# Four layers on one core: next image's query ahead, x loaded ahead, single places for weight products, dynamic products over 1024 pixels

**Profile.** The page is one execution under the profiler, slowest core; times in us unless marked ns, Lnnn a source line. Parts: engine busy times, 40 slices in busy tenths (PEclk is TensorE's granted clock), DMA queues, the critical chain, the costliest instruction groups (busy, mean ns, idle before and its releaser), DMA issues.

```text
span 5133.3 us, 53915 instructions
## 1 busy us (share of the span) xinstructions
PE 3638.0 (71%) x20052; PEld 2004.3 (39%) x20052; DVE 3661.7 (71%) x4996; ACT 1755.8 (34%) x2417; POOL 356.5 (7%) x245
## 2 busy tenths in 40 slices
PE   5566676877767687677868767676876778687543
PEld 2232334434343444434344343434434343344332
DVE  5278786867878686786868678686867868687732
ACT  1233333333333433333343243334334333433410
POOL 0000000100000000000000000000000000000001
PEclk9778798988989798888989889898988989899776
DMA  9324345364544536455353644535364453646563
GB/s 421 117 54 88 101 106 147 82 165 122 132 125 98 151 85 166 122 122 134 90 158 88 165 123 116 136 85 165 90 165 122 114 138 82 167 91 157 131 157 91
DMA packets 648677, 663.34 MB, mean 129 GB/s; under 512 B 467872, under 2 KB 549792, under 8 KB 644448
## 3 DMA queue, kind: packets, MB, share of 16 engines
q1 hardware_dynamic: 644432, 652.45, 49.1%
q0 software_dynamic: 3984, 7.45, 0.5%
HBM read 280.10 MB, written 275.78 MB: 108 GB/s over the span
## 4 chain that ended last, share of the span: by engine, by line
PE 29%; DVE 25%; SPq 15%; ACT 12%; DMA 9%; issue 8%; POOL 2%; DVEq 0%; ACTq 0%; POOLq 0%
PE ps L572 8%; SPq L518 5%; DVE work L962 5%; DVE work L953 4%; SPq L457 3%; SPq L470 3%; DMA near<-img_dram 3%; PE ps L707 3%; PE ps L784 3%; DVE spread L1247 3%; DVE partial L1236 3%; DMA x<-x_in 3%; PE ps L759 2%; PE ps L637 2%; SPq L489 2%
## 5 line engine op out<-in xcount | busy, mean ns | idle before, releaser
L759 PE MATMUL ps<-spread,cst 128*128 128x448 f32 x576 | 341.5, 680 | 435.1 <-DVE spread L1236 302.4
L1247 DVE TENSOR_TENSOR spread<-spread,partial 128x1344 f32<-128x1344 f32 x384 | 598.3, 1558 | 13.3
L1236 DVE TENSOR_TENSOR partial<-haty,hatx 128x1344 f32<-128x1344 f32 x384 | 596.5, 1553 | 5.0
L637 PE MATMUL ps<-work,w2x 128*128 128x512 f32 x1152 | 536.8, 606 | 75.1 <-DVE work L953 64.0
L1236 DVE TENSOR_TENSOR spread<-haty,hatx 128x1344 f32<-128x1344 f32 x288 | 445.5, 1556 | 194.6 <-ACT qx L1408 64.1
L1490 ACT ACTIVATE partial<-spread 128x128 f32<-128x128 f32 x288 | 124.2, 431 | 1097.7 <-PE ps L761 1069.3
L795 PE MATMUL ps<-samp,wout 128*128 128x256 f32 x1024 | 278.0, 420 | 226.4 <-ACT samp L1506 220.6
L953 DVE SCALAR_TENSOR_TENSOR work<-ps,cols,qx 128x512 f32<-128x512 f32 x576 | 405.4, 746 | 15.3 <-PE ps L637 5.5
L784 PE MATMUL ps<-band,near 128*16 128x96 f32 (+1 forms) x8192 | 277.4, 300 | 123.5 <-DMA near<-img_dram 108.9
L572 PE MATMUL ps<-xp,wts 128*128 128x512 f32 x640 | 327.7, 664 | 41.3 <-ACT work L1417 28.5
L637 PEld LDWEIGHTS ps<-work,w2x 128*128 128x128 f32 x1152 | 205.9, 189 | 385.4 <-DVE work L953 234.4
(11 more groups left out here) (254 smaller groups left out, 5785.1 us busy)
## 6 DMA issues: line engine op xcount, KB each, us to landing
band<-taps_dram SPq DMA_DIRECT2D x512, 384.0 KB
taps_dram<-partial SPq DMA_DIRECT2D x1280, 48.0 KB
work<-xp SPq DMA_DIRECT2D x128, 396.0 KB, 6.7
near<-img_dram SPq DMA_DIRECT2D x256, 128.0 KB
qx<-xp SPq DMA_DIRECT2D x64, 396.0 KB, 5.4
img_dram<-band SPq DMA_DIRECT2D x6, 4096.0 KB, 42.8
taps_dram<-band SPq DMA_DIRECT2D x6, 4096.0 KB, 87.1
om_now<-om SPq DMA_DIRECT2D x32, 576.0 KB, 4.9
```

The lines of the kernel that those rows point to most:

```text
L637: pe.matmul(bank(4 + i % 4), w2x[:, half, tap, :], tr[:, h * HALF:(h + 1) * HALF], start=True, stop=True).then_inc(s_w, 1)
L759: pe.matmul(bank(1, inner), ident, parts[:, 1, :], start=True, stop=False)
L1236: return build(vec.tensor_tensor(o, haty[:, :, 3 * i:3 * i + 3, :].rearrange("p e j a -> p j e a"), cells, ALU.mult))
L1247: done = build(vec.tensor_tensor(total, total, spare, ALU.add))
```

**Timings so far.**

- median of 3 runs: 5145.61 us (5139.66 to 5161.02)
- profiled execution, its own time: 5135.12 us
- its span, first to last instruction: 5133.3 us
- TensorE matmul busy: 3638.0 us (71%)
- TensorE weight load busy: 2004.3 us (39%)
- VectorE busy: 3661.7 us (71%)
- ScalarE busy: 1755.8 us (34%)
- GpSimd busy: 356.5 us (7%)
- mean granted TensorE clock: 0.854 of full speed

**Task.**

```
x = x + L0(gn(x))   # q = W x + b; softmax(q q^T) q, over channels
x = x + L1(gn(x))   # "dynamic" 3x3: per-pixel kernels made from t = relu(gn(W1 x)), applied to xv = Wv x
x = x + L2(gn(x))   # depthwise 3x3, bn, relu, prune; pointwise, bn, relu, prune
x = x + L3(gn(x))   # deformable sampling (DCNv3): xproj, offsets and mask from a depthwise branch,
                    # 9 taps x 16 groups bilinear samples per pixel, output projection
```

**Modification.**

1. The next image's q, its transposes and its scores leave `side` on TensorE and ScalarE and go into `first`, so they stand beside the mask softmax, the sign and the hats of the image before. TensorE's group sums in `first` now wait until all eight tiles of offsets and mask have left PSUM. On ScalarE the copies of the transposed q stand between the sign and the hats.
2. SP loads the next x right after the replicated copies of the fourth layer, ahead of the projected image. The statistics on VectorE move with it, ahead of the layer norm's centering.
3. Every product and every addition of a weights row has a place of its own. All tables are new.
4. In the dynamic product VectorE handles both halves of a tap in one instruction of 1024 pixels, out of two PSUM banks; TensorE waits once per tap.

```diff
-BUILD_AT = [(-27.568, -18.088), (-3.65, 0.4), (4.295, 5.235), ...
-KEEP_AT = [-46.257, -26.169, 3.012, 9.528, 12.166, 15.581, 22.704, 29.776, ...
-FIRST_AT = [70.053, 71.549, 71.605, 72.913, 73.521]
+BUILD_AT = [(-23.237,), (-18.966, -17.389, -16.547), (2.131, 2.595, 2.883, 2.893, 5.68), ...
+KEEP_AT = [-49.23, -41.605, -2.595, 0.807, 0.817, 23.144, 27.259, 29.479, ...
+FIRST_AT = [63.105, 71.962, 72.533, 72.643, 73.156]
+QUERY_AT = [75.605, 75.749, 75.759, 76.664, 81.526, 81.536, 92.465, 92.475, 93.544]
+KEPT_AT = [74.805, 75.39]
+LOAD_AT = 51.936
...
                 replicate(f, 3)
+                yield LOAD_AT
+                if f + 1 < batches:
+                    load_x(f + 1)
                 yield STEP["L3"] + 8
...
-                if f + 1 < batches:
-                    load_x(f + 1)
                 yield STEP["sparse"] + 1
...
             def first(f):
                 yield FIRST_AT[1]
+                wait(pe, s_oms, f * TILES)
                 group_stats(f * 2 + 1, 4, OM + TG // 8)
...
-            def side(f):
-                yield STEP["L0"]
+                yield QUERY_AT[0]
+                wait(pe, s_oms, f * TILES)
                 pe.wait_ge(s_norm, f * 8 + 2)
                 for j in range(4):
                     product(4 + j, lambda k: wt("w0", k, j // 2 * P, P), lambda k: inner(k, j % 2 * HR, HR), s_q)
-                    yield STEP["L0"] + 1 + j
+                    yield QUERY_AT[1 + j]
...
-                yield STEP["L0"] + 6
+                yield QUERY_AT[5]
                 pe.wait_ge(s_qta, f * 4 + 4)
...
-                    if i >= 4:
-                        pe.wait_ge(s_wu, f * 2 * K * TAPS + i - 3)
+                    if i >= 4 and h == 0:
+                        pe.wait_ge(s_wu, f * K * TAPS + i // 2 - 1)
...
-                for i in range(K * TAPS * 2):
-                    half, tap, h = i // (2 * TAPS), i // 2 % TAPS, i % 2
...
+                for i in range(K * TAPS):
+                    half, tap = i // TAPS, i % TAPS
...
+                    ve.wait_ge(s_w, f * 2 * K * TAPS + 2 * i + 2)
+                    o = acc[:, half, :]
+                    t = o if tap == 0 else work[:, 3 * N:4 * N]
+                    kernels = ps[:, 4 + 2 * (i % 2):6 + 2 * (i % 2), :].rearrange("p b (h w) -> p (b h) w", w=W)
                     vec.scalar_tensor_tensor(
...
+                        out=t.rearrange("p (h w) -> p h w", w=W), in0=kernels,
+                        scalar=col("b2", half * TAPS + tap), in1=shifted(xvp, half, tap // 3, tap % 3, 0, H),
...
                     for step, i in enumerate(TAPS_NEAR[u][1:]):
-                        if step:
-                            yield BUILD_AT[u][1]
+                        yield BUILD_AT[u][2 * step + 1]
                         done = multiply(i, spare)
+                        yield BUILD_AT[u][2 * step + 2]
                         ve.wait_ge(s_wb, done)
...
                 yield from group_norm(f, 0, FIRST_AT[4] - 3)
+                for j in range(4):
+                    yield KEPT_AT[0]
+                    ac.wait_ge(s_q, f * 4 + j + 1)
+                    act.activation(q[:, j // 2, j % 2 * HALF:(j % 2 + 1) * HALF], bank(4 + j), ACT.Identity,
+                                   bias=col("q_bias", j // 2)).then_inc(s_qs, 1)
+                yield KEPT_AT[1]
+                wait(ac, s_counted, f)
+                for j in range(4):
+                    ac.wait_ge(s_qt, f * 4 + j + 1)
+                    act.activation(qT[:, 2 * j:2 * j + 2, :].rearrange("p t c -> p (t c)"), bank(4 + j), ACT.Copy)\
+                        .then_inc(s_qta, 1)
```

More of the change, by code:

```diff
@@ L81 @@
[L81 to L86, removed]
@@ new lines @@
+ONEHOT_AT = [21.054, 28.024, 57.867, 58.104]
+CHUNK_AT = [0.614, 39.216, 56.779, 62.78]
+EVICT_AT = [(18.42, 21.096), (32.19, 37.031), (54.681, 57.226), (70.177, 76.294)]
+BAND_AT = [6.339, 27.723, 45.432, 57.307]
+PROJECT_AT = [22.04, 23.125, 64.785, 90.643]
+RESULT_AT = [24.999, 50.936, 64.375, 76.073]
+STORED_AT = [23.4, 43.112, 67.648, 77.613]
+RANKS_AT = [-38.932, -1.109]
+LIST_AT = -4.816
+POINTERS_AT = [6.335, 7.346]
+PLACES_AT = [11.065, 14.87]
+VALUES_AT = 14.201
+TURNED_AT = [18.268, 18.895]
@@ L554, in first @@
                 yield FIRST_AT[1]
+                wait(pe, s_oms, f * TILES)
                 group_stats(f * 2 + 1, 4, OM + TG // 8)
+                yield QUERY_AT[0]
+                wait(pe, s_oms, f * TILES)
+                pe.wait_ge(s_norm, f * 8 + 2)
+                for j in range(4):
+                    product(4 + j, lambda k: wt("w0", k, j // 2 * P, P), lambda k: inner(k, j % 2 * HR, HR), s_q)
+                    yield QUERY_AT[1 + j]
+                pe.wait_ge(s_qs, f * 4 + 4)
+                for j in range(4):
+                    for t in (2 * j, 2 * j + 1):
+                        for k in range(K):
+                            mm = pe.transpose(bank(4 + j, P, (t % 2) * C + k * P), q[:, k, t * P:(t + 1) * P], ident)
+                    mm.then_inc(s_qt, 1)
+                yield QUERY_AT[5]
+                pe.wait_ge(s_qta, f * 4 + 4)
+                for k in range(K):
+                    for t in range(TILES):
+                        mm = pe.matmul(bank(4, C, k * C), qT[:, t, k * P:(k + 1) * P], qT[:, t, :],
+                                       start=(t == 0), stop=(t == TILES - 1))
+                        if t % 4 == 3 and (k, t) != (K - 1, TILES - 1):
+                            yield QUERY_AT[6 + 2 * k + t // 4]
+                mm.then_inc(s_sc, 1)
             def group_stats(stat, c, at=0):
@@ L578, in side @@
             def side(f):
-                yield STEP["L0"]
-                pe.wait_ge(s_norm, f * 8 + 2)
-                for j in range(4):
-                    product(4 + j, lambda k: wt("w0", k, j // 2 * P, P), lambda k: inner(k, j % 2 * HR, HR), s_q)
-                    yield STEP["L0"] + 1 + j
[L585 to L590, removed]
-                yield STEP["L0"] + 6
[L593 to L600, removed]
                 yield STEP["L0"] + 11
```

46 lines of the change are left out of this document (11 added, 35 removed).

**Predicted.** A serial chain of waits through all engines bounds the kernel, no single busy engine. Terms 1.5 + 1.5 + 2.3 + 0.5 + 1.0 = 6.8 us per period, 104 us in all, gave 5040 us; range 4990 to 5145.

**After the run.** The edit saved 2.3% of the run time.

The kernel after takes 5025.4 us (median of 4 runs, 5019.4 to 5031.0), before 5142.6 in the same comparison: ratio 0.9765, 95% interval 0.9738 to 0.9792. The prediction was 5040 us. The profiled execution spans 5023.9 us.

What follows compares the result with a forecast made beforehand.

Steps and rivals of the forecast that it cites:

- x loaded ahead: Loading the next x right behind the replicated copies ends the last offset eviction 5.7 us earlier; its statistics cost nothing.
- q behind the evictions: Between last eviction and sum of exponentials, group sums and the third quarter's sample give back part; 4.0 us gain left.
- The cost of q ahead of the hats: Softmax to hats: TensorE's q work and ScalarE's copies cut the gain from 4.0 to 1.5 us where the weights begin.
- TensorE relieved in the first part: From first weight product to next score maximum, without TensorE's q work, two waits go: 1.5 us gained per period.
- Products: Dynamic product: 18 instructions of 1024 pixels per image, each 1.28 us against 1.41 a pair: 2.3 us gained.
- Places: Three moves of single row places change what waits: net 0.5 us gained per period, bounds 1.5 lost and 2.0 gained.
- (c): Row 6's sum no longer precedes t's products, so xv and the steps behind come about 1.5 us earlier.
- The root: GpSimd's root near row 7's products: 1.96 us put in; at 0.70 us the period would be 1.26 us shorter.
- SP: Chunk load and write of x leave the stretch between the last stores and the copies: 1.0 us gained per period.
- the slower one: Rival: TensorE's new work stays at 1.2 GHz and holds the hats; 6.3 us more per period, 5240 us; chance 0.12.
- x was not late: Rival: x's load waits behind the copies, 5 us later, and the centering loses 3.2 us; 5092 us; chance 0.12.
- More: Rival: short samples, root at 0.70 us, upper bounds elsewhere; 9 to 10 us gained per period, 5000 us; chance 0.10.

Runs made afterwards that it cites:

- p1_load_early_alone: Kernel before, with only x loaded right behind the fourth layer's copies and its statistics ahead of the centering: 5058.4 us, ratio 0.9846.
- p2_stores_behind: Kernel before, with only row 14's stores and the third quarter's result moved behind the image writes on SP: 5027.1 us, ratio 0.9802.
- u4_load_and_stores_back: Kernel after, with x loaded behind the image writes again and row 14's stores, third quarter's result and chunk ahead of them: 5115.7 us, ratio 0.9974.

**Why the prediction was right, and where its steps were not.**

The time came out 15 us below the forecast, with the sign and the main mechanism right. That the sum came so near is in part luck: the stretch from the centering to the first weights gained 3.9 us more than forecast, and the other terms together some 2 less (first part 0.5, products 0.2, places 0.5, SP 0.9). By its steps (per period, means as in the table):

- **x loaded ahead: right, and undersized.** It put 5.7 us on the last eviction. From the centering to that eviction the mean fell by 7.2 (the other 2.2 of the 9.35 came ahead of the centering). The terms were read from one image, in which VectorE waited 4.62 us for x; over twelve images of before that wait is 5.7 us on average (2.9 to 10.2), and the last eviction ends 7.4 us behind TensorE's last tile (6.4 in the image read), in after 0.65. What the step overlooked is that another part of the change, SP's places, removed the wait as well; the prediction followed row 5's stores on SP but not row 14's.
- **q behind the evictions: the step that was mis-sized.** The prediction let the sample in front of the norm take 3.12 us and started the sum of exponentials 10.1 us after the last eviction; it is 8.04. It had taken the row's duration but not the state it was measured in: in before the sample followed a pause of TensorE that the wait for x made, and with the wait gone it takes 1.73. That stretch gives 2.0 us of the 3.9 by which centering to first weights (5.4 against 1.5) beat the forecast: 1.4 are the sample, the rest of it was not taken apart. The evictions above give another 1.5, and q's cost below 0.4.
- **The cost of q ahead of the hats: right.** It says softmax to hats takes 2.5 us longer (10.4 to 12.9 after the sum of exponentials); up to the first weights q's move costs 2.1, the time of the four copies of the transposed q.
- **TensorE relieved in the first part, 1.5 us: size roughly right (1.0), cause wrong.** With q back in `side` that part is 50.3 us, against 50.6 in after and 51.6 in before; where q never moved and x alone came earlier, it is 50.9 (p1_load_early_alone) and 50.8 (p2_stores_behind). So most of the 1.0 came with the wait for x, and none of it from q's leaving. Of the two waits of the earlier trace rows ScalarE's (1.1 on the mean) is gone in after, with q in `side` as well; TensorE's (0.53) is 0.61 in after and 0.20 with q in `side`. q's move, with the four places that go with it, was a loss of 25 us.
- **Products: right.** 1284 ns each by 288 instructions, 2.3 forecast, 2.1 seen in the stretch; undone alone they make the stretch 1.7 longer and the period 1.6, 28 us in all. It holds where VectorE does not wait for TensorE's second bank; with the old places it mostly does not pay.
- **Places, 0.5 us: nothing.** Row 7 waited 4.65 us for ScalarE, as forecast. But what (c) counted on, xv ready 1.5 us earlier, was lost to TensorE's projection, which waits 2.54 us for a one-hot that had moved behind the group norm; the prediction had not followed that move. The first dynamic product is where it was (+0.04).
- **The root.** The prediction put in 1.96 us, the row at this place, and kept 0.70 for the case that the neighbour waits. It took 0.75, and 1.96 again when the products were moved beside it. The Trainium skill (GPSIMD Engine Reference, section "8. Key points") says that GpSimd contends with VectorE instructions of two SBUF inputs; both durations agree with it, and by that rule the forecast would have been nearer, though in number alone: the first dynamic product came no earlier.
- **SP, 1.0 us: 0.1.** On the mean the copies start 61.3 us after the dynamic product's end, before 61.4. In after row 12's stores (5.94 us, from 2521.52 in the image shown above) stand right ahead of them; that these keep them back was not tested.

The rivals: the slower one fails at its own point, since the hats begin 20.5 us after the last eviction and not 30; x was not late; the products gained. *More* (5000 us) got two of its three conditions, short samples and a short root (0.75); the third, upper bounds elsewhere, was not reached.

**What to carry to other kernels.**

When a load is late, look at what its queue does before it: here two store places on SP were worth as much as the edit that was meant to fix it, and undoing one of two such fixes shows nothing, so undo both. A duration is read with its state: take a matmul group's time from an image where TensorE was busy before it, if the change makes it so, and take a wait's size as a mean over the images. Work moved into another engine's gap (q beside softmax) has to find a gap on every engine that it passes through; here ScalarE had none in front of the hats.

**What the runs showed of the hardware that was not expected.**

- The same 32 matmuls of the offsets take 11.87 or 13.56 us and nothing between, in different images of one execution: 13.56 in 4 of the last 15 images in before, in 1 in after, in none in u4_load_and_stores_back. In before's image the granted clock was 0.87 of full speed in that stretch (us, busy PE PEld DVE ACT POOL, clock, DMA, GB/s), in after's 1.00. The image of the earlier trace rows was one of the slower ones.

```profile
2629.22:2642.78 13.56, 13.56 (x32) 6.70 (x32) 4.50 (x6) 0.00 (x0) 1.53 (x1) 0.87 0.55 169
```

- Idle time of TensorE that costs nothing on the path can still be worth keeping short: bringing 16 matmuls forward made the next 16 take 8.60 us instead of 7.04, at a granted clock of 0.65 in their first half.
- What is open: the kernel with the two store places alone gained 8.3 us per image (means as in the table), 1.7 more than the early load alone; part of it is a sum of exponentials that starts 7.0 us after the last eviction instead of 7.9, the rest was not taken apart. Copies of the transposed q on VectorE, which idles ahead of the hats' product, were not tried.
